# Self-attention: the causal mask of single-head units added by VectorE within the row-maximum operation

## The diff under test

Max units of one head (query tiles 2 and 3, eight of the eleven in a group) get no mask matmul. Their one score matmul starts the bank. VectorE replaces the row-maximum reduction by an operation that adds a row of zeros and mask to the bank, writes the sum back to the bank and accumulates its maximum. The row (384 columns of zeros, then the 128x128 mask block) is built at the start of the stage in a buffer that is free there. Units of two and four heads stay as they are, and so do all units of the second kind of scores.

```diff
-            names = ("s_fill s_used s_so s_sh s_sc s_exp s_pv s_ob "
+            names = ("s_fill s_used s_so s_sh s_sc s_exp s_row s_pv s_ob "
...
+            NEVER = -3e38
...
+                mask_row = w_lo[:, 0, :]
...
                     @block.vector
                     def _(dve):
+                        nc.vector.memset(mask_row[:, 0:S - P].bitcast(f32), 0.0).then_inc(s["s_row"], 1)
+                        nc.vector.tensor_copy(mask_row[:, S - P:S], mask_qk[:, 0, :]).then_inc(s["s_row"], 1)
+                        dve.wait_ge(s["s_row"], 2)
...
-                                    nc.vector.tensor_reduce(out=row_max[:, g % 2, j:j + heads, q],
-                                                            in_=heads_of(bank, heads, (q + 1) * P), axis=AX.X, op=ALU.max)\
-                                        .then_inc(s["s_used"], 1)
+                                    width = (q + 1) * P
+                                    if heads > 1:
+                                        nc.vector.tensor_reduce(out=row_max[:, g % 2, j:j + heads, q],
+                                                                in_=heads_of(bank, heads, width), axis=AX.X, op=ALU.max)\
+                                            .then_inc(s["s_used"], 1)
+                                    else:
+                                        nc.vector.tensor_tensor_reduce(out=bank[:, 0:width], in0=bank[:, 0:width],
+                                                                       in1=mask_row[:, S - width:S].bitcast(f32), scale=1.0,
+                                                                       scalar=NEVER, op0=ALU.add, op1=ALU.max,
+                                                                       accum_out=row_max[:, g % 2, j, q:q + 1])\
+                                            .then_inc(s["s_used"], 1)
...
-                                nc.tensor.matmul(heads_of(bank, heads, width)[:, :, cut], ident_b[:, :], mask_qk[:, 0:heads, :],
-                                                 start=True, stop=False, skip_group_check=True)
+                                if heads > 1:
+                                    nc.tensor.matmul(heads_of(bank, heads, width)[:, :, cut], ident_b[:, :], mask_qk[:, 0:heads, :],
+                                                     start=True, stop=False, skip_group_check=True)
                                 for m in range(heads):
                                     last = nc.tensor.matmul(bank[:, m * width:(m + 1) * width], q_r[0:STACK, at + m, cut],
-                                                            k_r[0:STACK, at + m, 0:width], start=False, stop=m == heads - 1,
+                                                            k_r[0:STACK, at + m, 0:width], start=heads == 1, stop=m == heads - 1,
                                                             skip_group_check=True)
```

## The computation

```python
def sdpa(q, k, v, causal):
    scale = 1.0 / np.sqrt(q.shape[-1])
    scores = jnp.einsum('bhqd,bhkd->bhqk', q * scale, k)
    if causal:
        mask = jnp.tril(jnp.ones((q.shape[-2], k.shape[-2]), dtype=bool))
        scores = jnp.where(mask, scores, jnp.finfo(jnp.float32).min)
    p = jax.nn.softmax(scores.astype(jnp.float32), axis=-1).astype(q.dtype)
    return jnp.einsum('bhqk,bhkd->bhqd', p, v)
...
q, k = apply_rotary(q, k, position_ids, l)
ctx = sdpa(q, k, v, causal=True)
```

## The kernel as it stood

| | before |
|---|---|
| time, median of 3 | 2180.31 us (2179.99 to 2183.4) |
| span of the profiled execution | 2183.6 us |
| TensorE matmul, busy | 2022.3 us (93%) |
| TensorE weight load, busy | 1349.4 us (62%) |
| VectorE, busy | 1492.5 us (68%) |
| ScalarE, busy | 1006.7 us (46%) |
| max matmuls of self-attention, first to last start | 623.4 to 835.5 us |
| VectorE's waits for these matmuls | 67.1 us in 90 waits |

### One profiled run, no edit

How to read it: one execution, slowest core, us unless ns; L and a number is a source line. 1 busy time by engine, 2 the same in 40 slices (tenths; PEclk the granted TensorE clock), 3 DMA queues, 4 the chain that set the end, 5 groups by cost and what they waited for, 6 DMA issues and landing times. The chain is left out here.

```text
span 2183.6 us, 32815 instructions
## 1 busy us (share of the span) xinstructions
PE 2022.3 (93%) x12701; PEld 1349.4 (62%) x12718; DVE 1492.5 (68%) x2047; ACT 1006.7 (46%) x1748; POOL 503.2 (23%) x496
## 2 busy tenths in 40 slices
PE   6999997899979997888889999999998899999997
PEld 5788874677755554677634444444434678778885
DVE  5776786566547775656579999999952565866563
ACT  1333314445415554444348888888884222221111
POOL 0321231133301212332201213222132212221211
PEclk9999998799979999999979999999999899999999
DMA  3222112333367662585544354453501433344332
GB/s 139 70 99 80 40 53 86 113 122 122 99 173 171 171 166 87 207 263 195 156 124 84 71 97 83 78 98 69 97 17 26 124 88 102 98 110 112 99 94 58
DMA packets 174936, 236.99 MB, mean 109 GB/s; under 512 B 26234, under 2 KB 103166, under 8 KB 172570
## 3 DMA queue, kind: packets, MB, share of 16 engines
q1 hardware_dynamic: 166624, 223.71, 38.2%
q0 software_dynamic: 7856, 10.90, 1.8%
q10 hardware_dynamic: 288, 0.08, 0.0%
HBM read 169.61 MB, written 62.91 MB: 106 GB/s over the span
## 5 line engine op out<-in xcount | busy, mean ns | idle before, releaser
L2133 ACT ACTIVATE pT_x<-ps 128x512 f32<-128x512 f32 (+1 forms) x832 | 451.3, 595 | 85.3 <-PE ps L2231 57.6
L2172 DVE TENSOR_REDUCE quarters<-ps 128x2 f32<-128x804 f32 x480 | 454.4, 992 | 46.1 <-PE ps L2203 45.0
L2246 PE MATMUL ps<-pT_x,vx_ring 128*17 128x256 f32 (+1 forms) x3328 | 261.9, 388 | 0.2 <-ACT osb_x L2115 0.2
L106 PE MATMUL ps<-mi_h,w_hi 128*128 128x512 f32 (+1 forms) x440 | 174.0, 396 | 10.5 <-DVE mi_l L2427 10.5
L2392 POOL TENSOR_TENSOR sg<-sg,keep_all 128x512 f32<-128x512 f32 (+1 forms) x55 | 87.8, 1595 | 386.5 <-ACT sg L2371 386.5
L107 PE MATMUL ps<-mi_h,w_lo 128*128 128x512 f32 (+1 forms) x440 | 173.4, 394 | 0.0
L108 PE MATMUL ps<-mi_l,w_hi 128*128 128x512 f32 (+1 forms) x440 | 172.8, 393 | 0.0
L1320 DVE TENSOR_REDUCE row_max_s<-ps 128x1 f32<-128x384 f32 (+3 forms) x176 | 109.5, 633 | 67.9 <-PE ps L1352 67.1
L1292 ACT ACTIVATE pT_s<-ps 128x512 f32<-128x512 f32 (+1 forms) x176 | 96.0, 558 | 114.9 <-PE ps L1377 112.8
L100 DVE CAST w_hi<-w_raw 128x512 fp32r<-128x512 f32 (+1 forms) x165 | 84.4, 511 | 71.5 <-PE ps L108 65.5
L2246 PEld LDWEIGHTS ps<-pT_x,vx_ring 128*17 128x17 f32 (+1 forms) x3328 | 55.6, 95 | 110.9 <-issue 68.5
(11 more groups left out here) (350 smaller groups left out, 4816.6 us busy)
## 6 DMA issues: line engine op xcount, KB each, us to landing
qkv_l<-self_q_by_part SPq DMA_DIRECT2D x48, 256.0 KB, 4.5
qkv_h<-self_k_by_part SPq DMA_DIRECT2D x48, 256.0 KB, 6.6
w_raw<-L_xattn_l_gate SPq DMA_DIRECT2D x40, 256.0 KB, 2.9
w_raw<-L_xattn_l_up SPq DMA_DIRECT2D x40, 256.0 KB, 2.9
w_raw<-L_xattn_l_down SPq DMA_DIRECT2D x40, 256.0 KB, 2.7
kx_first<-cross_k_by_part SPq DMA_DIRECT2D x36, 200.2 KB, 6.7
cross_v_by_group<-v_aug SPq DMA_DIRECT2D x16, 442.0 KB, 3.8
vx_ring<-cross_v_by_group SPq DMA_DIRECT2D x16, 442.0 KB, 10.0
```

The lines of the kernel that those rows point to most:

```text
L106: nc.tensor.matmul(dst, ah, bh, start=start, stop=False, **how)
L2133: nc.scalar.activation(pT[0:kn, u % 3, j, :], ps[0:kn, 5 + v % 3, :], ACT.Exp, scale=SCALE)\
L2172: nc.vector.tensor_reduce(out=quarters[:, g % 2, pair, :, q, quarter], in_=ps[:, at:at + 2, 0:MAXW], axis=AX.X, op=ALU.max)\
L2246: last = nc.tensor.matmul(ps[j * HD:j * HD + CHD + 1, 4, queries], v_r[0:kn, g % RING, kt, j, :], pT[0:kn, u % 3, j, queries], start=kt == ...
```

## Forecast, written ahead of the run

The prediction took TensorE's order of work to bound the self-attention stage, the other engines having slack. It summed 2180.3 - 16.6 (mask matmuls) + 7 (bank waits) + 0.6 (setup) = 2171.3, about 2171 us, range 2162 to 2187.

## Measured

The kernel needs nearly the same time, 0.36% less.

| | before | after |
|---|---|---|
| time, median of 12 each, taken together | 2181.69 us (2178.59 to 2187.65) | 2174.06 us (2169.73 to 2179.35) |
| ratio after to before | | 0.9964 (0.9955 to 0.9974) |
| span of the profiled execution | 2183.6 us | 2170.6 us |
| VectorE, busy | 1492.5 us | 1497.2 us |
| TensorE matmul, busy | 2022.3 us | 2002.3 us |

The kernel became 7.6 us faster; the interval of the ratio stands for 5.7 to 9.8 us. The two profiled executions differ by more, 13.0 us, but they are single executions and lie at different places of a spread of some 9 us. From the first max matmul (623.4 and 622.1 us) to the last multiplication of the stage (starting at 858.70 and 851.13 us) they differ by 6.3 us; the rest lies in stages that did not change.

The account below looks back on a forecast made before the run.

Parts of the forecast that it names:

- TensorE without a gap is the bound, the others have slack.: Self-attention stage, about 623 to 838 us: TensorE busy 50.00 us of 50 sets the pace, VectorE busy only 39.12 us.
- 0.13 us for each of 128 units, 16.6 us in all.: TensorE in self-attention: removing 8 mask matmuls and their weight loads in each of 16 groups saves 16.6 us.
- the unit from which the price was worked out: Masked 512-column unit on TensorE, 740.83 to 741.18: 0.35 us, against about 0.22 us for 512 unmasked columns.
- The pass over the bank costs nothing more, the read of the accumulator 0.05 to 0.2 us.: VectorE's 128 reductions: two-operand pass at 690 ns costs nothing more; reading out the maximum adds 0.05 to 0.2 us each.
- 7 us given back because TensorE waits for banks that VectorE holds.: Self-attention: VectorE's work is uneven and only three banks separate the engines, so TensorE's waits give back 7 us.
- Setup of the mask row, under 1 us.: Two small operations that set up the mask row cost under 1 us, 0.6 in the sum.
- The way to the other side, a fused operation 0.45 us longer.: VectorE needs some 14 us a group of about 13.4, becomes the bound, kernel near 2191 us; chance of slower 0.19.

## Review

### Why the prediction came true, and where its steps missed

The forecast was 2171 us, 2162 to 2187, faster. Measured: 2174.06 us, 7.6 us under the kernel before. The main cause is that TensorE sets the pace of self-attention and lost 128 mask matmuls with their weight loads: a group of four heads went from 13.42 to 12.55 us. With the mask matmuls put back beside the fused VectorE operation the kernel took 2181.88 us, the time of before, so the gain is TensorE's alone.

- *TensorE without a gap is the bound, the others have slack.* Right. With VectorE's added work taken out again, and the mask matmuls still away, the time stayed at 2174.06 us.
- *0.13 us for each of 128 units, 16.6 us in all.* Too large. With the loads of keys, queries and values cut in both kernels, so that no transfer lengthens a later group, the change was worth 13.05 us by the medians and 11.6 us by the traces, from the first group's turn to the last one's. A group gains 0.87 us for its eight units, 0.11 a unit, and the first two intervals of the stage, start-up, gave little. Six of the eight units gained 0.11 to 0.13 us, as priced, one 0.08. But the unit from which the price was worked out gains 0.02: it stands behind short matmuls, where its own weight load does not hide, and went from 0.35 to 0.33 us, while the next went from 0.37 to 0.24. That the price fits the others is luck.
- *The pass over the bank costs nothing more, the read of the accumulator 0.05 to 0.2 us.* Nearly: the pass took 709 against 692 ns and 564 against 529, and pass and read together cost about 0.07 us net a unit, inside the estimate. The Trainium skill's page "VectorE: DVE Perf Modes", section "Two Vector instructions with no wait between them", says that an operation that also writes out its accumulator is two instructions. This trace agrees: 128 reads of 141 ns stand beside the 128 passes.
- *7 us given back because TensorE waits for banks that VectorE holds.* This step failed. No such giving back shows: with the plain reduction in place of the fused operation the median stayed at 2174.06 us, and an undisturbed group takes 12.55 us either way. About 5.4 us (13.05 less 7.6) was lost elsewhere. Each group's maxima go to the queries by two small transfers in a row, the first a write of 8 KB, issued behind the large loads. The faster groups issue it earlier while the loads drain no faster. The burst of the last four dense-weight transfers and the loads behind them needed 15.0 us until that write had landed, and 15.7 after the change; the write was issued 11.7 us into it before and 9.9 us after. So it took 3.3 us before, and TensorE's matmuls ran without a gap; after the change it took 5.8 us, and they waited 2.9 us and then ran for some 3 us at half clock. The group there took 17.06 us. With the loads of keys, queries and values cut, that write took 1.35 us and no such group was left. With only those four dense-weight transfers cut the long group vanished, and the kernel took 2169.97 us against 2174.06; the intervals overlap, so how much of the 5.4 us lies there is open, and with the plain reduction and the same burst that group took only 13.75 us in its profiled execution. The sum came near because a loss that nobody had foreseen stood in for a wrong term of nearly its size: that is luck.
- *Setup of the mask row, under 1 us.* It cost nothing that can be seen: the two operations (0.38 and 0.16 us) run from 622.17 to 622.63 us, and VectorE then still waited for its first bank until 623.50.
- *The way to the other side, a fused operation 0.45 us longer.* It did not come about; it was 0.07.

Open: whether the small write is late because it stands behind the loads in its own queue, or because they share the 16 DMA engines, whatever the queue. Sending it from another queue was not tried. The Trainium skill's page "DMA: Bandwidth & Descriptors", section "Issuing engines are not separate DMA queues", says that transfers started by different engines run on the same 16 DMA engines and interleave. By it, another issuing engine alone would not take the loads out of the way; no run here shows that.

### What to carry to other kernels

Where one engine is busy without a gap, time what you take off it from start to start of the instructions around, and at several places of the loop: what stands in front also decides whether the next weight load hides, and here the same saving was 0.13 us in one place and 0.02 in another. Then ask what comes earlier with the faster loop: here a small write behind large loads could take 3.3 us in the slower loop without a gap on TensorE, and took 5.8 us in the faster one. And cutting the bytes of the loads in both kernels shows in one pair of runs how much of the gain is lost there. Doing each half of a trade alone (new cost without the saving, saving without the cost) settles in two runs which engine pays.

### What the runs showed of the hardware that was not expected

- A gap of 2.9 us of TensorE in a stretch that was full otherwise was followed by a granted clock of 0.68 and then 0.50 in two steps of 2 us. The group with the gap lost 4.5 us, more than the wait itself. With the plain reduction a gap of 1.1 us in the same place was followed by no fall: the clock stayed at 1.00.
- The same 8 KB write took from 1.35 to 5.8 us, the long one behind a burst of loads with the DMA engines full. With the loads cut to a fraction of their bytes (48 instead of 166 GB/s), the one in question took 1.35 us again.
- Passing an extra SBUF operand and writing the sum back to PSUM hardly lengthened the VectorE pass: over 512 columns 709 ns, and 699 ns in the kernel with the mask matmuls put back, against 692 ns for a reduction that writes one column; over 384 columns 564 and 562 against 529 ns.
